# Retention with the decay of a 512-token tile carried by v: chunk states as plain sums in PSUM

### What is the reference?

```python
# per sequence; 8 heads of 128, gamma_h = 1 - 2**(-5-h), EPS = 1e-6
h = layernorm(x) * (1 + ca) + sa
q, k, v = h @ Wq, h @ Wk, h @ Wv                       # split in heads
ret[n] = sum over m <= n of gamma**(n-m) * (q[n].k[m]) / sqrt(128) * v[m]
ret = (ret - mean(ret)) * rsqrt(var(ret) + EPS)        # over each head's 128
x = x + ga * ((silu(h @ W_G) * ret) @ W_O)
h = layernorm(x) * (1 + cb) + sb
u = h @ W1 + b1
x = x + gb * (relu(u + a * sin(theta + 0.1 * u)) @ W2 + b2)   # a from the phases
# sa, ca, ga, sb, cb, gb = silu(c) @ wmod, ga and gb kept away from zero
```

### Which lines change?

v is multiplied by gamma**(-m), with m the position in the whole tile, as VectorE moves it out of PSUM (`v_copy`; ScalarE moved it before, unscaled). gamma**n and 1/sqrt(128) are dropped from q, and the group norm takes them up: epsilon is scaled per token, so the root is taken for each of the four chunks by itself. The mask is one 128x128 matrix of zeros and ones for all heads. TensorE accumulates the chunk states in PSUM: chunk c's sum is the product over chunks 0 to c, 1 + 2 + 3 + 4 matmuls for 4 before (1 + 2 + 3 for 3 in the last tile). VectorE adds the state carried from the tile before and casts all three in one operation; the chain and ScalarE's cast go. The loads of `qs` and `maskg` (512 KB each) become one of 64 KB. In tile 3 the clamp of gb moves from j = 5 to j = 4 and the second layer norm's `ln2_normalise(0, ...)` from j = 5 to j = 9.

```diff
@@ -21,7 +21,7 @@
 PI_LO = float(np.float32(np.pi - 3.140625))
 
 GAMMAS = 1.0 - np.exp2(-5.0 - np.arange(8, dtype=np.float64))
-GAMMA_C = [float(g ** 128) for g in GAMMAS]
+GAMMA_T = [float(g ** 512) for g in GAMMAS]
 
 
 def host_constants():
@@ -29,15 +29,12 @@
     cst["id_bf"] = np.eye(128, dtype=np.float32).astype(ml_dtypes.bfloat16)
     cst["ones"] = np.ones((128, 128), np.float32)
     n = np.arange(128, dtype=np.float64)
-    qs = np.stack([GAMMAS[h] ** n / np.sqrt(128.0) for h in range(8)])
-    cst["qs"] = np.ascontiguousarray(
-        np.broadcast_to(qs.reshape(1, 1024), (128, 1024))).astype(np.float32)
-    keep = (n[None, :] >= n[:, None])
-    cst["maskg"] = np.concatenate(
-        [keep * (GAMMAS[h] ** (-n))[:, None] for h in range(8)], axis=1).astype(np.float32)
+    cst["mask"] = (n[None, :] >= n[:, None]).astype(np.float32)
+    m = n[:, None, None] + 128.0 * np.arange(4)[None, :, None]
+    kg = GAMMAS[None, None, :] ** (-m)
     cst["cols"] = np.concatenate(
-        [np.stack([GAMMAS[h] ** (-n) for h in range(8)], axis=1),
-         np.full((128, 1), 1e-5), np.full((128, 1), 1e-6)], axis=1).astype(np.float32)
+        [kg.reshape(128, 32), (1e-6 * 128.0 * kg ** 2).reshape(128, 32), np.full((128, 1), 1e-5)],
+        axis=1).astype(np.float32)
     return cst
 
 
@@ -165,11 +162,9 @@
           at("w2q2", 98304, [128, 8, 1024], BF16), at("w2q3", 65536, [128, 8, 1024], BF16)]
     act = at("act", 131072, [128, 32, 512], BF16)
     A = 131072
-    qs = at("qs", A, [128, 8, 128])
-    maskg = at("maskg", A + 4096, [128, 8, 128])
+    mask01 = at("mask01", A, [128, 128])
     mst = at("mst", A + 8192, [128, 8, 128])
     acc_ca = at("acc_ca", A + 8192, [128, 1024])
-    chain = [at(f"chain{i}", A + 12288 + 1536 * i, [128, 3, 128]) for i in range(2)]
     mp = at("mp", A + 15360, [128, 8, 128], BF16)
     qring = [at(f"qring{i}", A + 17408 + 1024 * i, [128, 4, 128], BF16) for i in range(3)]
     kring = [at(f"kring{i}", A + 20480 + 1024 * i, [128, 4, 128], BF16) for i in range(2)]
@@ -177,7 +172,7 @@
     abuf = [at(f"abuf{i}", A + 23552 + 1024 * i, [128, 4, 128], BF16) for i in range(2)]
     ktm = [at(f"ktm{i}", A + 25600 + 1024 * i, [128, 4, 128], BF16) for i in range(2)]
     gated = [at(f"gated{i}", A + 27648 + 1024 * i, [128, 4, 128], BF16) for i in range(3)]
-    mb = at("mb", A + 30720, [128, 3, 128], BF16)
+    mb = [at(f"mb{i}", A + 4096 + 768 * i, [128, 3, 128], BF16) for i in range(2)]
     junk = at("junk", A + 31744, [128, 4, 128], BF16)
     hT0 = at("hT0", 163840, [128, 8, 512], BF16)
     hpre = at("hpre", 172032, [128, 4, 1024], BF16)
...
@@ -216,6 +211,9 @@
     vmean = at("vmean", C + 2496, [128, 2, 8])
     dummy = at("dummy", C + 2560, [128, 2])
     b1_c = vecs[:, 8:40]
+    kg = cols[:, 0:32].rearrange("p (c h) -> p c h", c=4)
+    eps_gn = cols[:, 32:64].rearrange("p (c h) -> p c h", c=4)
+    eps_ln = cols[:, 64:65]
 
     hbuf = [hT0, hT1]
 
...
@@ -495,15 +491,18 @@
                         else:
                             tensor.wait_ge(s_m3, n)
                     for c in range(4 if n < 24 else 3):
-                        mm = tensor.matmul(psum[5][:, c * 128:(c + 1) * 128], ktm[n % 2][:, c, :],
-                                           v_sb[:, c, h * 128:(h + 1) * 128], start=True, stop=True)
+
+                        for e in range(c + 1):
+                            mm = tensor.matmul(psum[5][:, c * 128:(c + 1) * 128], ktm[n % 2][:, e, :],
+                                               v_sb[:, e, h * 128:(h + 1) * 128],
+                                               start=(e == 0), stop=(e == c))
                     mm.then_inc(s_kv, 1)
 
                 def av(n):
                     t, h = n // 8, n % 8
                     p = psum[6 + n % 2]
                     tensor.wait_ge(s_mask, n + 1)
-                    tensor.wait_ge(s_mb, n + 1)
+                    tensor.wait_ge(s_m3, n + 1)
                     if t > 0:
                         tensor.wait_ge(s_mp, n - 7)
                     if n >= 2:
@@ -514,7 +513,7 @@
                         mm = tensor.matmul(out, abuf[n % 2][:, c, :], v_sb[:, c, h * 128:(h + 1) * 128],
                                            start=True, stop=not cross)
                         if cross:
-                            st = mp[:, h, :] if c == 0 else mb[:, c - 1, :]
+                            st = mp[:, h, :] if c == 0 else mb[n % 2][:, c - 1, :]
                             mm = tensor.matmul(out, qring[n % 3][:, c, :], st, start=False, stop=True)
                     mm.then_inc(s_av, 1)
 
@@ -645,13 +644,12 @@
                                       bias=bi[:, dk:dk + 1], scale=sc[:, dk:dk + 1]
                                       ).then_inc(sem_copied(key), 1)
 
-                def vg_copy(t, j):
+                def g_copy(t, j):
                     w, half, c = vg_kind(t, j)
                     key = ("vg", t, j)
                     wait_full(scalar, key)
-                    dst = v_sb if w == "v" else g_sb
-                    scalar.activation(dst[:, c, half * 512:(half + 1) * 512], bank(key)[:, :],
-                                      AF.Copy if w == "v" else AF.Silu).then_inc(sem_copied(key), 1)
+                    scalar.activation(g_sb[:, c, half * 512:(half + 1) * 512], bank(key)[:, :], AF.Silu
+                                      ).then_inc(sem_copied(key), 1)
 
                 def k_copy(n):
                     key = ("k", n)
@@ -661,8 +659,8 @@
 
                 def ktm_copy(n):
                     scalar.wait_ge(s_ktp, n + 1)
-                    scalar.activation(ktm[n % 2][:, :, :], psum[4][:, :], AF.Copy,
-                                      scale=cols[:, n % 8:n % 8 + 1]).then_inc(s_ktm, 1)
+                    scalar.activation(ktm[n % 2][:, :, :], psum[4][:, :], AF.Copy
+                                      ).then_inc(s_ktm, 1)
 
                 def squares(n):
                     p = psum[6 + n % 2]
@@ -672,19 +670,16 @@
                                                accum_out=ss[:, n % 2, c:c + 1])
                     op.then_inc(s_gsq, 1)
                     scalar.wait_ge(s_gsq, n + 1)
-                    scalar.activation(gstd[:, n % 2, :], ss[:, n % 2, :], AF.Sqrt,
-                                      bias=cols[:, 9:10], scale=1.0 / 128.0).then_inc(s_gstd, 1)
+                    for c in range(4):
+                        op = scalar.activation(gstd[:, n % 2, c:c + 1], ss[:, n % 2, c:c + 1], AF.Sqrt,
+                                               bias=eps_gn[:, c, n % 8:n % 8 + 1], scale=1.0 / 128.0)
+                    op.then_inc(s_gstd, 1)
 
                 def m4_cast(n):
                     h = n % 8
                     scalar.wait_ge(s_m4, n + 1)
-                    scalar.activation(mp[:, h, :], mst[:, h, :], AF.Copy, scale=GAMMA_C[h]
+                    scalar.activation(mp[:, h, :], mst[:, h, :], AF.Copy, scale=GAMMA_T[h]
                                       ).then_inc(s_mp, 1)
-
-                def m_cast(n):
-                    scalar.wait_ge(s_m3, n + 1)
-                    scalar.activation(mb[:, :, :], chain[n % 2][:, :, :], AF.Copy,
-                                      scale=GAMMA_C[n % 8]).then_inc(s_mb, 1)
 
                 def gT_copy(n):
                     key = ("gT", n)
@@ -694,13 +689,13 @@
 
                 def ln_std(b):
                     scalar.wait_ge(s_lnv, b + 1)
-                    scalar.activation(stdA[:, :], mvA[:, :, 1], AF.Sqrt, bias=cols[:, 8:9]
+                    scalar.activation(stdA[:, :], mvA[:, :, 1], AF.Sqrt, bias=eps_ln
                                       ).then_inc(s_lns, 1)
 
                 def ln2_std(t):
                     scalar.wait_ge(s_l2v, 4 * (t + 1))
                     scalar.activation(std2[:, 4 * t:4 * t + 4], mv2[:, 4 * t:4 * t + 4, 1], AF.Sqrt,
-                                      bias=cols[:, 8:9]).then_inc(s_l2s, 1)
+                                      bias=eps_ln).then_inc(s_l2s, 1)
 
                 def tail_before(t, j):
                     n0 = 8 * t
...
@@ -744,9 +735,8 @@
                     for j in range(16):
                         if t > 0:
                             tail_before(t - 1, j)
-                        vg_copy(t, j)
-                        if t > 0:
-                            tail_behind(t - 1, j)
+                        if vg_kind(t, j)[0] == "g":
+                            g_copy(t, j)
                         if t in (1, 2) and j == 7:
                             ln_std(t + 1)
                     if t == 0:
@@ -762,8 +752,6 @@
                         if s >= 4:
                             gT_copy(n - 4)
                         k_copy(n)
-                        if s >= 1:
-                            m_cast(n - 1)
                         if t == 3 and s == 0:
                             wait_copied(scalar, ("sb", 0))
                             wait_copied(scalar, ("cb", 0))
@@ -779,8 +767,6 @@
```

(85 more changed lines are left out.)

### What does the profiler show before the change?

One profiled execution on the slowest core, in us unless ns is written; L12 is line 12 of the kernel. 1 busy time (PEld: TensorE's weight loads), 2 busy tenths in 40 slices (PEclk: granted clock), 3 DMA queues, 4 the chain that ended last, 5 costly groups with the idle time before them and its releaser, 6 DMA issues.

```text
span 978.6 us, 13992 instructions; the slowest of 8 cores (959.9 to 978.6 us)
## 1 busy us (share of the span) xinstructions
PE 813.2 (83%) x4408; PEld 397.0 (41%) x4408; DVE 528.4 (54%) x984; ACT 311.1 (32%) x722; POOL 119.0 (12%) x220
## 2 busy tenths in 40 slices
PE   0118877998879989978838959999999999999993
PEld 0113434454434544444313424444444444444441
DVE  2748498548853883456616712378326762377331
ACT  0103355544643664446401400243003420133000
POOL 1120000001101111213403301100110001100010
PEclk9999999999999999989978979999999999999997
DMA  8799652356543524943995942202121012100111
GB/s 209 198 251 247 196 185 91 90 160 189 145 132 101 136 94 91 192 127 73 160 172 168 191 99 72 80 1 87 47 83 44 12 33 85 65 22 1 44 65 43
DMA packets 37815, 109.61 MB, mean 112 GB/s; under 512 B 5360, under 2 KB 5616, under 8 KB 37744
## 3 DMA queue, kind: packets, MB, share of 16 engines
q0 software_dynamic: 22912, 56.64, 26.5%
q1 hardware_dynamic: 14256, 51.91, 17.4%
q10 hardware_dynamic: 576, 0.17, 0.1%
HBM read 114.99 MB, written 16.78 MB: 135 GB/s over the span
## 4 chain that ended last, share of the span: by engine, by line
PE 61%; DMA 15%; DVE 12%; issue 6%; ACT 4%; POOL 1%; DVEq 0%; ACTq 0%; POOLq 0%; SPq 0%
PE pb L627 22%; PE pb L608 19%; PE pb L468 6%; PE pb L457 5%; DMA xres<-L_attn_X 5%; PE pb L538 3%; DMA w2q<-L_ffn_W 3%; DMA slot<-L_wmod 3%; DMA slot<-L_attn_X 2%; ACT junk L671 2%; DVE gated L954 2%; DMA ones_sb<-ones 2%; DVE chain L937 1%; DVE acc L874 1%; PE pb L424 1%
## 5 line engine op out<-in xcount | busy, mean ns | idle before, releaser
L608 PE MATMUL pb<-hT,w1q 128*128 128x512 bf16 x1024 | 227.0, 383 | 24.5 <-DVE xres L966 20.6
L627 PE MATMUL pb<-w2q,act 128*128 128x512 bf16 x1024 | 227.9, 382 | 10.7 <-DMA w2q<-L_ffn_W 10.7
L608 PEld LDWEIGHTS pb<-hT,w1q 128*128 128x128 bf16 x1024 | 100.5, 99 | 147.0 <-issue 29.9
L627 PEld LDWEIGHTS pb<-w2q,act 128*128 128x128 bf16 x1024 | 99.9, 98 | 128.4 <-issue 14.0
L780 ACT ACTIVATE u<-pb,be_c 128x512 bf16<-128x512 f32 x128 | 87.7, 687 | 178.1 <-PE pb L608 171.9
L1093 DVE SCALAR_TENSOR_TENSOR t<-u,ap_c,pb 128x512 f32<-128x512 bf16 x128 | 95.5, 746 | 42.8 <-ACT u L780 41.0
L1108 DVE TENSOR_TENSOR t<-pb,gb 128x512 f32<-128x512 f32 x32 | 22.1, 692 | 163.5 <-PE pb L627 163.5
L644 ACT ACTIVATE hT<-pb,sb_c,cb_c 128x512 bf16<-128x512 f32 x32 | 24.5, 774 | 146.0 <-PE pb L424 145.8
L1097 DVE TENSOR_SCALAR act<-t,vecs_sb 128x512 bf16<-128x512 f32 x128 | 62.4, 487 | 14.1 <-DVE t L1093 0.5
L468 PE MATMUL pb<-hT,wk 128*128 128x512 bf16 x256 | 61.9, 386 | 6.8 <-DVE xres L966 6.2
L468 PE MATMUL pb<-hT,wq 128*128 128x512 bf16 x256 | 61.5, 384 | 4.6 <-DVE qring L909 1.5
(11 more groups left out here) (118 smaller groups left out, 853.1 us busy)
## 6 DMA issues: line engine op xcount, KB each, us to landing
slot<-L_wmod SPq DMA_DIRECT2D x48, 512.0 KB, 6.6
xres<-L_attn_X POOLq DMA_DIRECT2D x32, 256.0 KB, 4.6
x_scratch<-xres POOLq DMA_DIRECT2D x32, 256.0 KB, 3.0
slot<-x_scratch SPq DMA_DIRECT2D x16, 512.0 KB, 6.8
w1q<-L_ffn_W POOLq DMA_DIRECT2D x32, 256.0 KB, 16.4
w2q<-L_ffn_W POOLq DMA_DIRECT2D x32, 256.0 KB, 26.5
xres<-x_scratch POOLq DMA_DIRECT2D x32, 256.0 KB, 3.1
OUT<-xres POOLq DMA_DIRECT2D x32, 256.0 KB, 2.3
```

Of the source, the lines that this page charges most:

```text
L608: mm = tensor.matmul(p[:, :], w1[q][:, dk, f * 128:(f + 1) * 128], hT0[:, dk, :], start=(dk == 0), stop=(dk == 7))
L627: mm = tensor.matmul(p[:, :], act[:, fk, c * 128:(c + 1) * 128], w2[fk // 8][:, fk % 8, half * 512:(half + 1) * 512], start=(fk == 0), sto ...
```

### How fast was the old version?

| | before |
|---|---|
| time, median of 3 (lowest to highest) | 978.98 us (977.69 to 979.08) |
| the profiled execution: its time | 980.15 us |
| its span on the slowest core (core 2) | 978.6 us |
| spans of the 8 cores | 959.9 to 978.6 us |
| TensorE busy (matmuls, modelled ends) | 813.2 us, 83% |
| VectorE busy | 528.4 us, 54% |
| ScalarE busy | 311.1 us, 32% |
| mean granted TensorE clock, core 2 | 0.967 |
| chain that ended last | TensorE 61%, DMA 15%, VectorE 12%, issue 6%, ScalarE 4% |

### What did the forecast say?

It took TensorE as nearly full in the v/g phases and VectorE as limiting heads of tiles 0 and 1. Stops and matmuls (+4.5 +6 +2 +3) less gains (-4 -4 -1 -1.5) gave about +5: 983 us, 8 in 10 between 970 and 995.

### Did it help?

Run time went up by 1.6%.

The changed kernel takes 994.1 us (median of 4 runs, 993.4 to 994.8), the kernel before 979.0 us: a ratio of 1.0161 with a 95% interval of 1.0133 to 1.019, slower by about 15 us. In the profiled executions the slowest core's span goes from 978.6 to 991.7 us, by 13.1 us.

The account below looks back on a forecast made before the run.

Parts of the forecast that it names:

- 15.5 us of stops and added matmuls: Retention, v/g phases and heads: the forecast's losses, +4.5 +6 +2 for stops and +3 for added state matmuls.
- 10.5 us of gains: Head slots of the four tiles: -4 -4 -1 -1.5 us, tails included, for the shorter states path.
- The heads of tile 0 would start 4 to 5 us later: Tile 0: v's evictions queue behind the next layer norm, TensorE stops near 101, and five products remain when VectorE frees near 110.
- the 5 to 7 us forecast: Tile 0: with 1 MB less loaded ahead, the x rows should land 5 to 7 us earlier.
- The heads of tile 0 would gain 4 us by the shorter states path: Tile 0 heads: fewer chained VectorE operations and no cast before the output product, about 4 us gained.
- 3 us of stop in each of tiles 1 and 2, 2 us in tile 3: v/g phases: eight statistics passes precede the last v eviction in tiles 1 and 2; the clamp precedes four in tile 3.
- 4 us gained in the heads of tile 1: Tile 1 heads, limited by VectorE: the shorter states path was counted to gain about 4 us.
- 3 us for 168 more matmuls, hidden in tiles 0 and 1: Heads: added state matmuls cost about 9 us of TensorE, hidden where VectorE limits; 3 us count in tiles 2 and 3.
- The other side, about 968 us if the stops were absorbed: Whole kernel: most of the 21.4 us of waits go for at most 9 us of matmuls; faster by over 0.2%: 0.33.

### Why was the prediction right in its direction and low in its size?

It forecast 983 us, about 5 us more than before as the difference of 15.5 us of stops and added matmuls and 10.5 us of gains (979 and 5 make 984); measured were 994.1 us against 979.0. The way and the mechanism were right, the size was a third of it. By the phases of the profiled executions the stops cost 26.3 us, where 12.5 had been forecast.

**The main cause: v's evictions stand in VectorE's in-order queue behind other work, and TensorE, with three PSUM banks, can't wait for them.** The four v/g phases grew by 26.3 us in the changed kernel. With v's eviction given to VectorE in the kernel as it was (and tile 3's clamp and normalisation moved as in the change), the time went from 978.8 to 996.5 us. With everything of the change kept and only the layer norm's work (and one small read, of `cb_c`) moved in the same engine's queue, so that v goes first, it was 969.4 us, and with v back on ScalarE (unscaled) 975.3. There the four v/g phases are 2.8 us longer than before, so 23.5 of the 26.3 us hang on v's eviction.

**The heads of tile 0 would start 4 to 5 us later: this step failed most.** They start 13.8 us later. The stop was seen rightly (TensorE stops at 101.7 us, forecast 101), but three things were off. First, the forecast's own numbers give more than it wrote: VectorE free near 110 and five products of 1.75 us behind it end at 118.7 us, 9 us after the 109.6 of before; it named nothing that takes up the rest. Second, the x rows came less early than the 5 to 7 us forecast. The last statistics began at 105.6 for 109.6 us on the slowest cores, 4 us earlier, and 1.9 us earlier at the median of the eight; TensorE stood still for 10.9 us, until 112.7 for the forecast 110. An estimate from the 256 GB/s that the kernel before moved from 90 to 98 us gives 3.8 us for the 0.98 MB that are no longer loaded. Third, the matmuls behind the stop ran at half clock, 0.50 in the first 4 us and 0.70 in the next 4, which cost 2.9 us more; the sum had no term for it. The Trainium skill, "TensorE: Matmul & The Clock Gate", Part 1: The HAM clock gate, says that this clock has two states, half and full, and that "the default state is throttled, and activity releases the throttle". The rows agree, with 0.50 after ten microseconds without a matmul and 1.00 from 120 us.

**The heads of tile 0 would gain 4 us by the shorter states path: right, and more came on top.** They are 8.9 us shorter. With v on ScalarE, where they start as early as before, they are 3.7 us shorter, and not in the first two slots: that is the path. With v's move in the kernel as it was they are 4.8 us shorter, in the first two slots: that is time made good after a late start. Before, TensorE stood there for 2.77 us, until VectorE had normalised the next tile's x rows, and VectorE then waited 1.62 and 2.77 us for modulation rows; after the late start the rows are normalised, and VectorE does not wait for modulation rows. The two make 8.5 of the 8.9. Tile 0 as a whole lost 4.9 us where 0.5 had been forecast.

**3 us of stop in each of tiles 1 and 2, 2 us in tile 3: right in kind, low in size.** These phases grew by 3.2, 5.7 and 3.6 us. In tile 1 the stop of 3.18 us behind the statistics was there, and half clock behind it: seven matmuls in 3.15 us. In tile 2 there were two stops of 2.1 us, one behind the statistics as forecast, one behind the last mask and gate of the tile before, which the forecast did not count; the mean clock over the phase was 0.88, where it had been 0.96. In tile 3 TensorE waited 3.0 us for v, 1.45 of them behind the clamp and 1.12 behind the last gate of the tile before, and the clock stayed at 1.00.

**4 us gained in the heads of tile 1: too much.** They became 1.7 us shorter. The chain of four and the cast are gone, but VectorE takes up a gate only after ScalarE's roots, and the four of a head take 0.86 us where one took 0.30. That this ate the rest is argued from the rows; no run tried it.

**3 us for 168 more matmuls, hidden in tiles 0 and 1: right.** With one matmul per chunk again, the heads of tiles 2 and 3 were 2.6 us shorter together, tile 1 by 0.4, and tile 0 not at all.

**The other side, about 968 us if the stops were absorbed: not what happened, but its number was about right.** `av` waits 5.9 us for the states instead of 21.4, and the kernel whose VectorE serves v first takes 969.4 us. That is in part luck: up to 3.5 us, what TensorE waited for `cb_c` before, may come from reading it earlier, which the forecast did not have.

The Trainium skill, "TensorEngine Tiling (Array Packing)", section PSUM Bottleneck, advises for tiled arrays, which this kernel does not use, to evacuate PSUM with both ScalarE and VectorE. Here giving v to VectorE cost 18 us in one order of its queue (996.5 for 978.8 us), and in another order the changed kernel took 969.4 us, less than the kernel before.

### What carries over to other kernels?

Before an eviction moves to another engine, look at what stands ahead of it in that engine's queue, not at the engine's busy share: VectorE was busy 54% before and after, and statistics that waited for their input rows, with the normalisation behind them, stood ahead of an eviction and stopped TensorE for 10.9 us. Here the slack was the number of free PSUM banks times the time of a product, 3 x 1.75 us; work longer than that, or work that waits for a transfer, goes behind the evictions or between them. Count a stop of TensorE with the slow matmuls behind it.

### What did the runs show of the hardware that was not expected?

A stop of 3.18 us was already followed by matmuls at about half clock (seven in 3.15 us, where seven of 0.22 us make 1.5), on all eight cores, so the stop of tile 1 cost more than its length. After the stops of 1.1 to 2.3 us in tile 3 the matmuls ran at full clock. A square root of one column per partition costs ScalarE nearly as much as one of four, 0.28 us for 0.30, so that the four of a head took 0.86 us. And loading 0.98 MB less ahead of the x rows brought the last of them only 4 us earlier on the slowest cores, and 1.9 us at the median of the eight.
